# Two-layer attention kernel: the values of both layers are made in a first stage and read back from DRAM in every step

## What was changed

The values of both layers are now made in a first stage of 32 units. A unit is one tile of 128 tokens of the context, loaded as the stationary operand, against 512 columns of Wv (12 matmuls), so that tokens come out on the partitions. The bias of layer 0 is added on DVE, the high part is made on ACT, the low part on DVE, and both parts go to a DRAM tensor, 512 KB a unit, through four slots. Each of the 32 steps loads its 512 KB from there into one buffer as soon as the step before has read it. The values product, the four transposes and the eviction and split of the values leave the steps. The norms of both halves and the turning of the position tables move into the first stage. Step 1 of layer 1 now does the outputs ahead of the projections, where before it did the values ahead of the scores.

```diff
 FFN0_SET = GROUPS
 L1_SET = GROUPS + 1
+UNITS, SETS, SLOTS, VALUE_BANKS = 4 * TILES, 4, 4, (2, 3, 4, 5)
+WIDE_SPLITS = KC + SETS - 1
 BRIDGE, HALF0_ITERATIONS, HALF0_LAST = 9, 17, 16
 HALF0_START, HALF0_OPS, HALF0_ROUND = 4, 6 * HALF0_ITERATIONS, 6 * HALF0_ITERATIONS + 1
...
-        v_hi = sb("v_hi", [P, 2, 2, DH], F32R)
-        v_lo = sb("v_lo", [P, 2, 2, DH], F32R)
+        v = sb("v", [P, 2, 2, 2, DH], F32R)
...
+        def unit_bank(u):
+
+            return ring[:, VALUE_BANKS[u % 4], :]
+
+        def unit_slot(u):
+
+            return (o_hi, o_lo)[u % SLOTS // 2][:, 2 * (u % 2):2 * (u % 2) + 2, :]
+
+        def wide_set(w):
+
+            return (wo_raw, wo_hi, wo_lo) if w % 2 else (wq_raw, wq_hi, wq_lo)
...
+            def wide_columns(w):
+                return wv_of[w // 2][:, :, w % 2 * D:w % 2 * D + D]
+
+            def load_wide(w):
+                sp.wait_ge(wv_lo_done, KC + w - 2)
+                sp.wait_ge(wv_hi_done, KC + w - 1)
+                sp.dma_start(wide_set(w)[0][:], wide_columns(w)).then_inc(wv_in, 16)
+
+            def store_unit(u):
+                w, t = u // TILES, u % TILES
+                sp.wait_ge(v_split, u + 1)
+                sp.dma_start(values[w // 2, t // HT][:, :, t % HT, w % 2 * D:w % 2 * D + D], unit_slot(u).bitcast(F32)).then_inc(v_stored[u % SLOTS], 16)
+
+            def load_values(layer, g, h, previous):
+                if previous is not None:
+                    sp.wait_ge(att[layer]["pv_ready"], previous)
+                sp.dma_start(v[:].bitcast(F32).rearrange("p l a f n -> p (l a f) n"),
+                             values[layer, h].rearrange("p l t n -> p (l t) n")[:, :, bass.ds(g * DH, DH)]).then_inc(v_in, 16)
...
+            sp.dma_start(all_biases, bqkv0[:, :]).then_inc(mix_in, 16)
             for c in range(KC):
+                sp.dma_start(wide_set(0)[0][:, c, :], wide_columns(0)[:, c, :]).then_inc(wv_first[c], 16)
                 sp.dma_start(rot[:, c, :], ctx_of[:, c, half(0)]).then_inc(ctx_in[c], 16)
...
-            sp.wait_ge(zt_ready, TILES)
-            load_wo(0, 0)
+            for u in range(UNITS):
+                store_unit(u)
+                if u == 4:
+                    load_wide(2)
...
+                if u == 2 * TILES:
+                    sp.wait_ge(wv_lo_done, KC + 2)
+                    load_w(*qkv_loads(0)[0], 0, None)
+                if u == 3 * TILES:
+                    sp.wait_ge(wv_lo_done, KC + 3)
+                    load_wo(0, 0)
+                if u == 2 * TILES + 4:
+                    for i in range(SLOTS):
+                        sp.wait_ge(v_stored[i], 16 * 2 * TILES // SLOTS)
+                    load_values(0, 0, 0, None)
+            for i in range(SLOTS):
+                sp.wait_ge(v_stored[i], 16 * UNITS // SLOTS)
             with sp.Fori(1, GROUPS) as g:
                 load_qkv(0, g, g)
                 sp.wait_ge(att[0]["qk_read"], g * 10)
                 load_qk_bias(g)
                 sp.wait_ge(wo_lo_done, g)
                 load_wo(0, g)
-                sp.wait_ge(att[0]["vt_out"], g * 2)
-                load_v_bias(g)
+                load_values(0, g - 1, 1, g * 8 - 4)
+                load_values(0, g, 0, g * 8)
...
             def chunks(w, cols=slice(0, DH)):
                 return [w[:, c, cols] for c in range(w.shape[1])]
 
+            def ctx_chunks(w, h):
+                return [in_quads(w[:, c, half(h)]) for c in range(KC)]
...
@@ -616,51 +669,16 @@
                                                q_by_seq[:, seq].rearrange("p h s -> p (h s)"), start=True, stop=True)
                         mm.then_inc(a["scores_ready"], 1)
 
-                values_first = layer_of(a) and isinstance(s, int) and s == 1
+                outputs_first = layer_of(a) and isinstance(s, int) and s == 1
                 if layer_of(a) and isinstance(s, int) and s == 2:
-                    pe.wait_ge(mix_in, 16)
+                    pe.wait_ge(mix_in, 32)
                     pe.wait_ge(consts_made, 3)
                     for c in range(KC):
                         mm = pe.matmul(sums_bank, ones, mix_w[:, c, :], start=(c == 0), stop=(c == KC - 1))
                     mm.then_inc(consts_made, 1)
-                if values_first:
-                    pe.wait_ge(a["qk_read"], s * 5 + 4)
-                elif not first:
-                    make_scores()
-
-                if st.fresh:
-                    pe.wait_ge(wv_hi_done, st.n + 1)
-                    pe.wait_ge(wv_lo_done, st.n + 1)
-                def turn_values():
-
-                    pe.wait_ge(a["vt_out"], s + 1)
-                    if five and not last:
-                        pe.wait_ge(a["qk_read"], s * 5 + 6)
-                    for b in range(HT):
-                        mm = pe.transpose(bank(r, 6)[:, tok(b)], v_t[:, tok(b)], ident[:])
-                    mm.then_inc(a["vtr_ready"], 1)
-
-                if first:
-                    pe.wait_ge(a["qk_read"], 3)
-                elif not (isinstance(s, int) and s == 1):
+                make_scores()
+                if not (isinstance(s, int) and s < 2):
                     pe.wait_ge(a["o_added"], s * 4 - 4)
-                elif not layer_of(a):
-                    pe.wait_ge(cos_out, 1)
-                if not layer_of(a) and not first and h == 0:
-                    pe.wait_ge(sin_out, 1)
-                if not tables_too:
-                    split_product(value_bank(layer_of(a), s, r), chunks(wv_hi), chunks(wv_lo),
-                                  chunks(ctx_hi, half(st.h)), chunks(ctx_lo, half(st.h))).then_inc(a["vt_ready"], 1)
-                if first or values_first:
...
                     def previous_outputs():
                         pe.wait_ge(a["o_split"], s * 4)
@@ -668,71 +686,60 @@
                             pe.wait_ge(wo_hi_done, st.o_prev + 1)
                             pe.wait_ge(wo_lo_done, st.o_prev + 1)
 
+                def output(i):
+                    if not outputs_first:
+                        pe.wait_ge(a["qk_read"], s * 5 + 5 + i + (2 if five else 1))
+                    project_out(a, bank(r, 7 + i), i)
+
...
-                        pe.wait_ge(*((sin_out, 2) if h == 0 else (cos_out, 2)))
+                    if outputs_first:
+                        previous_outputs()
+                        for i in range(HT):
+                            output(i)
                     project_qk(a, st.h_next, lambda j: bank(r, j), new_set=(st.n_next if st.fresh_next else None),
-                               previous=s * 4 - 4, five=(s if five else None), parts=bool(values_first))
-                    turn_values()
-                    previous_outputs()
-                    for i in range(HT):
-                        pe.wait_ge(a["qk_read"], s * 5 + 5 + i + (2 if five else 1))
-                        project_out(a, bank(r, 7 + i), i)
-                if tables_too:
-                    pe.wait_ge(a["qk_read"], 9)
-                    turn_tables(0, 0)
-                elif not last:
-                    pe.wait_ge(a["qk_read"], s * 5 + (8 if first else 9 if bridge else 10))
-                sines_too = not layer_of(a) and isinstance(s, int) and s == 1
-                if sines_too:
-                    pe.wait_ge(a["o_added"], 3)
-                    turn_tables(1, 0)
-
-                pe.wait_ge(a["v_split"], s + 1)
+                               previous=s * 4 - 4, five=(s if five else None), parts=bool(outputs_first),
+                               outputs_first=bool(outputs_first))
+                    if not outputs_first:
+                        previous_outputs()
+                        for i in range(HT):
+                            output(i)
+                if not last:
+                    pe.wait_ge(a["qk_read"], s * 5 + (9 if bridge else 10))
+
+                pe.wait_ge(v_in, 16 * (s + (2 * GROUPS * layer_of(a) + 1)))
...
                     pe.wait_ge(a["pt_split"], s * 2 + f + 1)
-                    for v, probs_t, start, stop in ((v_hi, probs_t_hi, True, False), (v_hi, probs_t_lo, False, False),
-                                                    (v_lo, probs_t_hi, False, True)):
+                    for part, probs_t, start, stop in ((0, probs_t_hi, True, False), (0, probs_t_lo, False, False),
+                                                       (1, probs_t_hi, False, True)):
                         for kh in range(2):
                             for i in range(QUADS):
-                                mm = pe.matmul(bank(r, 11 + i)[:, f * GH * S:(f + 1) * GH * S], v[quad(i), kh, f, :],
+                                mm = pe.matmul(bank(r, 11 + i)[:, f * GH * S:(f + 1) * GH * S], v[quad(i), part, kh, f, :],
                                                probs_t[quad(i), f, kh, :], start=start and kh == 0, stop=stop and kh == 1)
...
-            def bridge_halves(a, st, turn_values):
+            def bridge_halves(a, st):
 
                 s, r = st.s, st.banks
 
...
```

(145 more changed lines are left out.)

385 lines of the change are left out of this document (156 added, 229 removed).

## The program it belongs to

```python
q = (query @ Wq + bq).reshape(B, L, NKV, G, HDIM)
k_, v_ = jnp.split(kv @ Wkv + bkv, 2, axis=-1)
k = k_.reshape(B, Lk, NKV, HDIM)
v = v_.reshape(B, Lk, NKV, HDIM)
scores = jnp.einsum('blkgd,bmkd->bkglm', q, k) * scale
attn = jax.nn.softmax(scores, axis=-1)
o = jnp.einsum('bkglm,bmkd->blkgd', attn, v).reshape(B, L, NHEAD * HDIM)
return o @ Wo + bo
...
x = x + _L0_xattn_ref(_layernorm(x, axis=-1), ctx_4096, ...)
x = x + _L0_ffn_ref(_layernorm(x, axis=-1), ...)
x = x + _L1_xattn_ref(_layernorm(x, axis=-1), ctx_4096, ctx_4096, pos_BxS2, mask_BxSxS2_ik0, ...)   # no biases; rotary q and k, mask
x = x + _L1_ffn_ref(_layernorm(x, axis=-1), ...)
```

## Baseline

| what | us |
| --- | --- |
| time, median of 3 runs (lowest to highest) | 1201.08 (1198.42 to 1202.41) |
| profiled execution, its own time | 1199.44 |
| its span in the trace | 1197.6 |
| PE busy | 1132.8 (95%) |
| DVE busy | 779.2 (65%) |
| POOL busy | 598.5 (50%) |
| ACT busy | 540.0 (45%) |

### Profiler output for the unedited kernel

The page is one execution under the profiler, slowest core; times in us unless marked ns, Lnnn a source line. Parts: engine busy times, 40 slices in busy tenths (PEclk is TensorE's granted clock), DMA queues, the critical chain, the costliest instruction groups (busy, mean ns, idle before and its releaser), DMA issues.

```text
span 1197.6 us, 19653 instructions
## 1 busy us (share of the span) xinstructions
PE 1132.8 (95%) x7068; PEld 893.3 (75%) x7068; DVE 779.2 (65%) x2086; ACT 540.0 (45%) x914; POOL 598.5 (50%) x379
## 2 busy tenths in 40 slices
PE   5999999999999999999999999999999999998673
PEld 4788788888888888777777888888887788877421
DVE  6654545454545454585787555555676988889998
ACT  4534333333323242422455455554445555543673
POOL 4552222130414141250678888888857888883002
PEclk9999999999999999999999999999999999999787
DMA  6420202020202010010122222222222222200001
GB/s 220 115 89 1 89 0 88 0 79 9 79 9 79 9 48 32 10 63 1 51 83 81 77 74 88 81 70 72 84 89 89 88 89 88 74 1 1 1 18 53
DMA packets 59119, 71.00 MB, mean 59 GB/s; under 512 B 7088, under 2 KB 31280, under 8 KB 59056
## 3 DMA queue, kind: packets, MB, share of 16 engines
q1 hardware_dynamic: 58096, 69.11, 18.2%
q0 software_dynamic: 384, 1.05, 0.5%
q10 hardware_dynamic: 576, 0.02, 0.0%
HBM read 68.07 MB, written 2.10 MB: 59 GB/s over the span
## 4 chain that ended last, share of the span: by engine, by line
PE 78%; DVE 12%; POOL 4%; ACT 2%; issue 2%; DMA 1%; POOLq 0%; SPq 0%; DVEq 0%; ACTq 0%
PE ring L525 23%; PE ring L527 22%; PE ring L526 22%; PE scores L615 4%; PE ring L721 3%; DVE red L2157 2%; DVE fac L2159 2%; DVE sink_t L2154 2%; POOL rot L1376 1%; DVE probs L1799 1%; POOL q L1379 1%; PE ring L640 1%; POOL wo_lo L1350 1%; DVE o_lo L1840 1%; ACT wo_hi L1009 1%
## 5 line engine op out<-in xcount | busy, mean ns | idle before, releaser
L525 PE MATMUL ring<-z_hi,wq_hi 128*128 128x512 f32 x512 | 200.5, 392 | 1.0 <-POOL wq_lo L1350 0.9
L525 PE MATMUL ring<-wo_hi,o_hi 128*128 128x512 f32 x496 | 197.7, 399 | 3.7 <-DVE o_lo L1840 2.0
L527 PE MATMUL ring<-z_hi,wq_lo 128*128 128x512 f32 x512 | 199.4, 390 | 0.0
L526 PE MATMUL ring<-z_lo,wq_hi 128*128 128x512 f32 x512 | 199.4, 389 | 0.0
L527 PE MATMUL ring<-wo_hi,o_lo 128*128 128x512 f32 x496 | 194.2, 392 | 0.0
L526 PE MATMUL ring<-wo_lo,o_hi 128*128 128x512 f32 x496 | 193.8, 391 | 0.0
L1638 DVE TENSOR_TENSOR x<-ring,x 128x512 f32<-128x512 f32 x120 | 82.3, 687 | 129.7 <-PE ring L527 128.3
L1394 POOL TENSOR_TENSOR probs<-probs,row_inv_sb 128x512 f32<-128x512 f32 x64 | 65.9, 1051 | 196.8 <-DVE row_inv_sb L1816 196.8
L1350 POOL TENSOR_TENSOR wq_lo<-wq_raw,wq_hi 128x2048 fp32r<-128x2048 f32 x22 | 101.5, 4612 | 78.9 <-ACT wq_hi L1009 78.9
L1350 POOL TENSOR_TENSOR wo_lo<-wo_raw,wo_hi 128x2048 fp32r<-128x2048 f32 x22 | 102.0, 4637 | 72.8 <-ACT wo_hi L1009 72.8
L1133 ACT ACTIVATE o_hi<-ring 128x512 fp32r<-128x512 f32 x128 | 65.9, 601 | 129.2 <-PE ring L721 127.3
(11 more groups left out here) (321 smaller groups left out, 2262.5 us busy)
## 6 DMA issues: line engine op xcount, KB each, us to landing
wq_raw<-in_wq SPq DMA_DIRECT2D x23, 1024.0 KB, 5.5
wo_raw<-in_wo SPq DMA_DIRECT2D x22, 1024.0 KB, 5.4
wk_raw<-in_wk SPq DMA_DIRECT2D x15, 256.0 KB, 5.1
wv_raw<-in_wv SPq DMA_DIRECT2D x15, 256.0 KB, 4.3
wk_raw<-in_wkv SPq DMA_DIRECT2D x8, 256.0 KB, 5.6
wv_raw<-in_wkv SPq DMA_DIRECT2D x8, 256.0 KB, 2.7
out_x<-x SPq DMA_DIRECT2D x8, 256.0 KB, 2.0
x<-in_x SPq DMA_DIRECT2D x4, 256.0 KB, 4.6
```

Of the source, the lines that this page charges most:

```text
L525: pe.matmul(dst, hi_a[c], hi_b[c], start=(c == 0), stop=False)
L526: pe.matmul(dst, hi_a[c], lo_b[c], start=False, stop=False)
L527: last = pe.matmul(dst, lo_a[c], hi_b[c], start=False, stop=stop and c == n - 1)
```

## Measured

Slower: a run takes 3.1% more time than it did.

The changed kernel takes 1237.57 us (median of 4 runs, 1235.53 to 1238.65) against 1200.01 us before (4 runs, 1198.42 to 1202.41): a ratio of 1.0309, 95% interval 1.0285 to 1.0334. It is 3.1% slower. The profiled execution has a span of 1233.7 us, 36.1 us more than the 1197.6 us before.

The account below looks back on a forecast made before the run. The prediction took the tensor engine (PE) to bound the kernel wherever the change acts. From 1201 us it took 14 for transposes and 3 at the start, added 4 for stores and 9 for lost cover: 1197 us, range 1184 to 1210.

Parts of the forecast that it names:

- 14 for the transposes: In the 32 steps, four transposes turning the values leave the tensor engine, saving 0.45 us a step, 14 us in all.
- 3 at the start: At the kernel's start, values need only context and weights, not the norm, so idle tensor-engine time gives back 3 us.
- 4 for the stores: In the first stage of roughly 100 us, first stores queue behind first loads on nearly full DMA engines: 4 us of stalls.
- 9 for lost cover: At places where the values product (2.7 us) hid latencies no other work can hide, removing it costs 9 us.
- the steady steps: Steps away from the edges stay without gaps, about 10% shorter, with GpSimd busy some 90%.
- the matmul count: The 384 value matmuls only move from the steps to the first stage, so they neither gain nor cost.
- The strongest counter-case named: Layer 1's steady steps too short for rotation, split and softmax chains: 1 us stall in each of 14, 1211 us; slower had 0.32.
- five places: Three places in layer 1 at 2 to 2.7 us, plus layer 0's end and the first step, make 9 us.
- the end of layer 0 and the first step together: Lost cover at the end of layer 0 and at the first step costs about 2 us.
- the wait ahead of the first scores: Ahead of layer 1's first scores, losing the values product as cover costs 2 to 2.7 us.
- The wait for k: At step 1 of layer 1, the tensor engine already waited for GpSimd's k; lost cover adds 2 to 2.7 us.
- The wait ahead of the last probabilities product: Ahead of the last probabilities product, where the tensor engine already waited 2.2 us, lost cover adds 2 to 2.7 us.

## Looking back

### Why the prediction was wrong

The forecast was 1197 us (1184 to 1210), made of 1201 us, less 14 for the transposes and 3 at the start, plus 4 for the stores and 9 for lost cover; measured were 1237.6 us, 3.1% over the kernel before. The term that failed is the 9 us: the steps at the edges of the loops lost 36 us. A balance of the two traces: 14 us less for the transposes, 36 us more at the edges, 8 us more in the first stage and 5 us that the steady steps fell short of 3.15 us each make about the 36.1 us by which the span grew.

**The main cause.** The values product of a step (12 matmuls, 2.7 us) was free in part: in the steps at the edges of the loops TensorE had it to do while GpSimd, ScalarE and VectorE finished the split weights and rotated keys that the next product needs. Moved into the first stage it costs its full price there, but those steps do not get shorter; TensorE waits where the product stood. The run that shows it puts 84 matmuls, 19.1 us of work, back into seven such steps of the changed kernel: the time went from 1237.6 to 1239.2 us, 1.6 us more, so 17.5 us of these products had been free. The waits at those places, 2.8 us in the kernel before and 25.7 us after the change, fell to 6.2 us. That is about half of what the edges lost: nine intervals became 10.9 us longer where the steady rate would have made them 25 us shorter, 36 us in all, and with the seven products back they still take 451.2 us against 438.3 before. The traces show where more of it went ahead of step 9 of layer 1: GpSimd ends the split of Wo 36.6 us after the scores of step 8 before and 36.0 us after the change, so the 2.8 us that step 8 gave up came back as a wait there, beside the 2.7 us of the product. For the rest, see the order, the clock and what is left open.

**Right: the matmul count and the steady steps.** The forecast had the steady steps free of waits and 3.2 us shorter (2.7 us of product and 0.45 us for turning the values). The 13 steady steps of layer 0 went from 31.45 to 28.36 us, the ten of layer 1 to 28.4 to 29.2 us. The strongest counter-case named, 1 us of stall in each of 14 steady steps of layer 1, came in a small part: steps 3 to 8 of layer 1 fell by 2.9 us each, 0.2 us less than hoped for, and steps 11 to 14 by 2.35 us, 0.8 us less, with waits of 0.3 to 0.4 us for VectorE.

**Wrong: the number and price of the places that lose cover.** The forecast put 9 us on five places, three in layer 1 at 2 to 2.7 us and 2 us for the end of layer 0 and the first step together. Of the three in layer 1 one came as priced: the wait ahead of the first scores grew from 0.96 to 3.52 us. The wait for k that the forecast put at step 1 stands in the trace ahead of the scores of step 10 (1.56 us before and after); step 1 had waited 0.43 us for q there and waits no longer. The wait ahead of the last probabilities product stayed (2.21 and 2.28 us). In layer 1 the forecast counted only places where the kernel before already waited, but a wait of zero says nothing of the slack behind it: TensorE waited 1.8 us in all for the splits of Wq and Wo before and 23.2 us after, at steps 1 and 15 of layer 0 and at steps 2, 9, 10 and 15 of layer 1. Cutting these splits to a quarter saved 18.7 us in the changed kernel and 8.6 us in the kernel before, so they account for 10.1 us of the difference between the two (these are in part the same microseconds as the 17.5 above); with them cut, the waits for the low parts of the outputs doubled from 4.0 to 8.3 us. No single engine owns the loss.

**Missing: the clock.** The forecast took the granted clock as full throughout. After the change the trace has 44 us at half clock before the attention ends, 3.4 us in the kernel before, each stretch at a wait of 2 to 7.4 us; matmuls there stand 0.43 us apart instead of 0.23. TensorE is busy for 1133.1 us as against 1132.8 although 128 transposes (0.45 us for four, 14 us) are gone; that balance gives an estimate of 14 us for the clock. The records agree: TensorE is busy for 34 of the 44 us, which at full clock would have taken half, 17 us less. The Trainium skill, "TensorE: Matmul & The Clock Gate", section "What's actually happening", says that the array's clock is gated between 1.2 and 2.4 GHz by how busy it was recently; the trace agrees, with granted clocks of 0.5 and 1.0 only and each stretch of 0.5 at a wait.

**Missing: a part of the new order.** In step 0 of layer 0 ScalarE now makes the outputs' high parts, which wait for the last product of the step, ahead of the split of the next Wq, although the weights had landed long before. With the old order put back in that place (and one other move, in step 0 of layer 1, that hardly changed its wait) the wait in step 1 fell from 5.3 to 1.1 us, the step from 37.3 to 30.3 us, and the time by 4.8 us. No product was put back in that run, so at this place the order and not the missing cover made most of the wait; about 3 us that the run with the matmuls put back saved here are the same microseconds.

**Wrong: the first stage.** The forecast gave 3 us back at the start and took 4 us for the stores. TensorE did start earlier (4.0 instead of 10.5 us), but 35.8 us and 372 matmuls at 0.227 us make 120.2 us, and the first scores came at 128.3: 8 us over, not 1 (2.2 us of it more waits, 2 us the turning of the tables that moved there, about 3 us of half clock, an estimate). The stores cost nothing: with 29 MB less traffic the kernel took 1238.8 us. The longest wait of the stage, 7.35 us, came from VectorE, whose four norm instructions took 5.2 us beside GpSimd's bias additions; with these moved away they took 1.9 us, the wait 4.1 us, and the kernel 1234.6 us.

**Left open.** Ahead of the last product of step 0 of layer 1 TensorE waits 4.6 to 5.4 us for a rotation on VectorE, whichever order the split of Wo has; which change made this wait was not tried further. Nor was the new order of step 1 of layer 1, outputs ahead of projections; from the scores of step 0 to those of step 3 layer 1 takes 89.1 us as against 83.7 before, and 90.9 with the product of step 2 put back. Of the 36 us at the edges the runs account for 17.5 us (cover) and 4.8 us (order), with some 3 us in both; the rest, the shorter step ahead of step 9 and the clock that fell behind the waits, is read from traces, not shown by a run.

### What to carry to other kernels

Work on the bounding engine that runs while others finish is not worth its duration when it is moved. Before moving it, read at each place where it stands when the next product's inputs were ready, above all in first, last and bridging steps, and not only where the engine waits already. Where another engine has no idle time left ahead of such a place, the shorter step in front of it comes back as a wait too. A wait of a few us costs more than itself where the clock falls behind it. When a large block is made in a stage of its own, the other engines' work that fitted between (norms, bias, splits) meets in that stage and can collide.

### What the runs showed of the hardware

- VectorE and GpSimd hold each other up on SBUF. The 128x512 norm (one input in SBUF) takes 0.54 us alone and up to 1.51 us beside GpSimd's additions; the subtraction of the row maxima takes 0.68 us in the median and up to 3.46 us beside a split of GpSimd. The Trainium skill, "SBUF — State Buffer", section "SBUF: two separate sides", calls the pair of ports that the two engines share an exclusive lock held for the whole instruction; the trace and the run with the additions moved agree (5.21 to 1.92 us for four norms; GpSimd's additions, too, take 1.44 us beside the norms and 1.28 us without them). VectorE's 0.69 us instructions of the stage that read PSUM kept their length beside the same additions.
- Stores of 512 KB every 2.7 us with loads beside them, up to 316 GB/s in the first slice, cost no time that a run could show: with 29 MB less traffic the kernel took 1238.8 us. The stores landed in 4.4 to 4.6 us in the median.
